# Scores and mixings of two tiles in one burst, every engine ordered by pairs of tiles, and TensorE's program padded

### What does this kernel compute?

```python
def _layernorm(x, axis=-1, eps=1e-05):
    m = jnp.mean(x, axis=axis, keepdims=True)
    v = jnp.var(x, axis=axis, keepdims=True)
    return (x - m) / jnp.sqrt(v + eps)
...
        def proj(W, b):
            y = jnp.einsum('nse,fe->nsf', x, W) + b
            return y.reshape(n, s, h, d).transpose(0, 2, 1, 3)
        Q = proj(Wq, bq)
        K = proj(Wk, bk)
        V = proj(Wv, bv)
        scores = jnp.einsum('nqhd,nkhd->nhqk', Q, K) * scale
        attn = jax.nn.softmax(scores, axis=-1)
        out = jnp.einsum('nhql,nlhd->nqhd', attn, V)
        out = out.reshape(n, s, e)
        return jnp.einsum('nse,fe->nsf', out, Wo) + bo
...
            outs = jnp.zeros_like(t).at[b_ids, tok].add(ao)
            y = t + outs
            mu = jnp.mean(y, axis=-1, keepdims=True)
            var = jnp.var(y, axis=-1, keepdims=True)
            yn = (y - mu) * jax.lax.rsqrt(var + 1e-05) * ln_g + ln_b
...
    x = x + _layernorm(_L0_attn_ref(_layernorm(x, axis=-1), Wq, bq, Wk, bk, Wv, bv, Wo, bo), axis=-1)
    x = x + _layernorm(_L0_ffn_ref(_layernorm(x, axis=-1), attn_mask, Wg, Wq, bq, Wkv, bkv, Wo, bo, ln_g, ln_b), axis=-1)
    return x
```

### What does the change do?

On TensorE a turn of the loop now covers two tiles `a` and `b`: the scores of `a - 2` and `b - 2`, the mixings of `a - 4` and `b - 4`, then the projections of `a` and `b` with the outputs of `a - 4` and `b - 4` between them, and 56 empty instructions in four places. Before the loop 78 of them are put, and in the ending 21 in each of five places. `ps_s` and `ps_o`, of which half was used, now hold one tile in each half. `top`, `total` and `z` get a second buffer. The loops of VectorE, ScalarE, GpSimd and SyncE are rewritten by pairs in the same way, with a consumer of scores or mixings waiting for both tiles, and the order of the start and of the ending is changed on every engine.

```diff
-        top = sb("top", [P, 16, 2])
-        total = sb("total", [P, 16, 2])
+        top = [sb(f"top{i}", [P, 16, 2]) for i in range(2)]
+        total = [sb(f"total{i}", [P, 16, 2]) for i in range(2)]
-        z = sb("z", [P, 2, E])
+        z = sb("z", [P, 2, 2, E])
...
+        def half_of(t):
+            return slice(E // 2 * (t % 2), E // 2 * (t % 2) + E // 2)
+        def both(t):
+            return (t | 1) + 1
...
@@ vector
             def less_top(t):
-                scores = ps_s[:, :, 0:E // 2].rearrange("p r (i k) -> p r i k", k=H)
-                dve.wait_ge(s_ready, t + 1)
+                scores = ps_s[:, :, half_of(t)].rearrange("p r (i k) -> p r i k", k=H)
+                dve.wait_ge(s_ready, both(t))
...
-            for s in range(4, NT - 2):
-                y_in(s - 3)
-                less_top(s - 1)
-                y_stats(s - 3)
-                weigh(s - 1)
-                k_turn(s)
-                p_turn(s - 1)
-                o_low(s - 2)
...
+            for p in range(2, NV - 1):
+                a, b = 2 * p, 2 * p + 1
+                v, u = p - 3, p - 4
+                if pair(v):
+                    y_in(b - 6)
+                    y_stats(b - 6)
+                less_top(a - 2)
+                less_top(b - 2)
+                o_low(a - 4)
+                o_low(b - 4)
+                k_turn(a)
+                weigh(a - 2)
+                weigh(b - 2)
+                q_turn(a)
+                p_turn(a - 2)
+                p_turn(b - 2)
+                if pair(v):
+                    x1_stats(v)
+                k_turn(b)
+                if p + 2 < NV:
+                    x_moments(p + 2)
+                y_in(a - 4)
+                y_stats(a - 4)
+                if pair(u):
+                    z_stats(u)
+                q_turn(b)
+                if pair(v):
+                    z_scale(v)
...
@@ tensor
             def scores(t):
                 pe.wait_ge(qT_done, t + 1)
                 pe.wait_ge(k_moved[t % 2], 4 * DMA * (t // 2 + 1))
-                if t:
+                if t % 2 == 0 and t:
                     pe.wait_ge(sub_done, t)
...
+            def spare(n):
+                for _ in range(n):
+                    nc.tensor.nop(hint='pad', nofuse=True)
...
+            spare(78)
             values(3)
-            output(1)
-            for s in range(4, NT - 2):
-                scores(s - 1)
-                mixed(s - 2)
-                keys(s)
-                queries(s)
-                values(s)
-                output(s - 2)
+            for p in range(2, NV - 1):
+                a, b = 2 * p, 2 * p + 1
+                scores(a - 2)
+                scores(b - 2)
+                mixed(a - 4)
+                mixed(b - 4)
+                keys(a)
+                queries(a)
+                spare(14)
+                values(a)
+                spare(14)
+                keys(b)
+                spare(14)
+                output(a - 4)
+                spare(14)
+                queries(b)
+                values(b)
+                output(b - 4)
...
+            scores(NT - 2)
+            scores(NT - 1)
             mixed(NT - 4)
             mixed(NT - 3)
+            values(NT - 1)
+            output(NT - 5)
             output(NT - 4)
+            output(NT - 3)
             mixed(NT - 2)
+            mixed(NT - 1)
             output(NT - 2)
             output(NT - 1)
```

More of the change, by code:

```diff
@@ L190, in fused, with turns, leans, late @@
         end_o_of = [o_sb[:, 0, 0, :], o_sb[:, 0, 1, :], x_in[1][:, 0, :], x_in[1][:, 1, :]]
-        y_bank = {NT - 3: ps_k[:, :], NT - 2: ps_q[:, :]}
+        y_bank = {END: ps_k[:, :], END + 1: ps_q[:, :], END + 3: ps_v[:, :]}
+        end_by = {END: "ADA", END + 1: "AAA", END + 2: "AAD", END + 3: "ADD"}
+        def turns(t, k):
+            return end_by[t][:"ABC".index(k) + 1].count("A")
+        def leans(t, k):
+            return (end_by[t][0] == "D") + (k == "C" and end_by[t][2] == "D")
+        def late(v):
+            return v >= NV - 4
         def x1_of(t):
@@ L314, in _ @@
             next_x(4)
[L315 to L318, removed]
             load_r(1)
-            for s in range(4, NT - 2):
[L322 to L341, removed]
+            for p in range(2, NV - 1):
+                a, b = 2 * p, 2 * p + 1
+                values_back(a - 2)
+                values_back(b - 2)
+                keys_out(a)
+                if p - 2 >= 2:
+                    sp.wait_ge(x1_done, 2 * (p - 3))
+                    load_r(p - 2)
+                if p + 3 < NV:
+                    next_x(p + 3)
+                if pair(p - 5):
+                    store(p - 5)
+                if p + 2 < NV:
+                    next_xt(p + 2)
+                keys_out(b)
+                if p + 2 < NV:
+                    rows_of(p + 2)
+            values_back(NT - 4)
             values_back(NT - 3)
+            sp.wait_ge(x1_done, 2 * (NV - 4))
+            load_r(NV - 3)
+            store(NV - 6)
+            keys_out(NT - 2)
             sp.wait_ge(x1_done, 2 * (NV - 3))
             load_r(NV - 2)
-            keys_out(NT - 2)
-            sp.wait_ge(x1_done, 2 * (NV - 2))
-            load_r(NV - 1)
+            probs_half_out(NT - 4)
+            store(NV - 5)
+            keys_out(NT - 1)
+            probs_half_out(NT - 3)
             values_back(NT - 2)
-            keys_out(NT - 1)
             store(NV - 4)
@@ L354, in _ @@
             probs_half_out(NT - 1)
+            sp.wait_ge(x1_done, 2 * (NV - 2))
+            load_r(NV - 1)
+            end_store(END + 1)
+            end_store(END)
             store(NV - 3)
-            for t in range(END, NT):
-                end_store(t)
+            end_store(END + 2)
+            end_store(END + 3)
             for i in range(2):
@@ L401, in z_add @@
             def z_add(v, j):
+                if late(v):
+                    pool.wait_ge(z_done, 2 * v + j)
                 pool.wait_ge(zg_done, 2 * v + j + 1)
-                nc.gpsimd.tensor_tensor(z[:, j, :], z[:, j, :], b_row[:, :], ALU.add).then_inc(z_done, 1)
+                nc.gpsimd.tensor_tensor(z[:, v % 2, j, :], z[:, v % 2, j, :], b_row[:, :], ALU.add).then_inc(z_done, 1)
             def out_add(v, j):
+                if late(v):
+                    pool.wait_ge(out_done, 2 * v + j)
                 pool.wait_ge(lnz_done, 2 * v + j + 1)
@@ L464, in _ @@
             x_low(2)
+            x_root(2)
+            x_low(3)
             normalise(0)
[L466 to L467 removed]
             normalise(1)
[L469 to L471 removed]
             x_root(3)
@@ L512, in _ @@
-            root("A", NV - 3)
[L513 to L518, removed]
+            low_o(0)
+            low_o(1)
+            for p in range(2, NV - 1):
+                a, b = 2 * p, 2 * p + 1
+                v, u = p - 3, p - 4
+                x_centre(a + 2)
+                if pair(v):
+                    root("A", v)
+                x_low(b)
+                if pair(u):
+                    if u == 0:
+                        pool.wait_ge(b_loaded, 3 * DMA)
+                    z_add(u, 0)
+                if pair(v):
+                    pool.wait_ge(r_loaded[v % 2], DMA * (v // 2 + 1))
+                    x1_add(v, 0)
+                normalise(a - 2)
+                normalise(b - 2)
+                if pair(v):
+                    x1_add(v, 1)
+                if pair(u):
+                    z_add(u, 1)
+                x_low(a + 2)
+                if pair(v):
+                    root("B", v, 1.0 + EPS, EPS * EPS)
+                if p + 2 < NV:
+                    x_root(p + 2)
+                x_centre(b + 2)
+                if pair(u):
+                    root("C", u)
+                    for j in range(2):
+                        out_add(u, j)
@@ new lines, in _ @@
+            z_add(NV - 5, 0)
+            z_add(NV - 5, 1)
+            x_low(NT - 1)
+            root("A", NV - 4)
+            normalise(NT - 4)
+            pool.wait_ge(r_loaded[(NV - 4) % 2], DMA * ((NV - 4) // 2 + 1))
+            x1_add(NV - 4, 0)
+            x1_add(NV - 4, 1)
+            root("C", NV - 5)
+            normalise(NT - 3)
+            root("B", NV - 4, 1.0 + EPS, EPS * EPS)
+            z_scale(NV - 4, 0)
+            z_scale(NV - 4, 1)
+            root("C", NV - 4)
+            out_add(NV - 4, 0)
@@ L519, in _ @@
+            out_add(NV - 4, 1)
+            normalise(NT - 2)
+            root("A", NV - 3)
+            normalise(NT - 1)
+            pool.wait_ge(r_loaded[(NV - 3) % 2], DMA * ((NV - 3) // 2 + 1))
+            x1_add(NV - 3, 0)
+            end_root_of("A", END)
+            x1_add(NV - 3, 1)
+            end_root_of("A", END + 1)
+            end_x_add(END)
+            end_x_add(END + 1)
             root("B", NV - 3, 1.0 + EPS, EPS * EPS)
-            for j in range(2):
-                out_add(NV - 4, j)
+            end_root_of("B", END, 1.0 + EPS, EPS * EPS)
@@ L522, in _ @@
```

(221 more changed lines are left out.)

243 lines of the change are left out of this document (96 added, 147 removed).

### What does the profiler show before the change?

How to read it: one execution, slowest core, us unless ns; L and a number is a source line. 1 busy time by engine, 2 the same in 40 slices (tenths; PEclk the granted TensorE clock), 3 DMA queues, 4 the chain that set the end, 5 groups by cost and what they waited for, 6 DMA issues and landing times.

```text
span 1686.3 us, 55468 instructions
## 1 busy us (share of the span) xinstructions
PE 1657.2 (98%) x22550; PEld 1320.8 (78%) x22550; DVE 1309.6 (78%) x2455; ACT 855.4 (51%) x1730; POOL 1285.2 (76%) x1303
## 2 busy tenths in 40 slices
PE   8999999999999999999999999999999999999994
PEld 6777887877878778788877877887887887787873
DVE  7687877877877877778778778778787787787777
ACT  4355455555544544554555555445445555555453
POOL 5577877877877778778778778787787787787777
PEclk9999999999999999999999999999999999999997
DMA  7666666666666666666666666666666676666553
GB/s 252 173 172 184 176 169 171 182 178 174 166 188 170 175 175 183 172 179 179 172 170 179 180 175 166 184 175 171 173 186 170 173 187 171 173 168 189 155 139 88
DMA packets 388635, 293.46 MB, mean 174 GB/s; under 512 B 296854, under 2 KB 296854, under 8 KB 388380
## 3 DMA queue, kind: packets, MB, share of 16 engines
q1 hardware_dynamic: 345552, 223.02, 49.8%
q10 hardware_dynamic: 42828, 66.90, 13.2%
HBM read 155.46 MB, written 67.24 MB: 132 GB/s over the span
## 4 chain that ended last, share of the span: by engine, by line
PE 95%; DVE 2%; issue 1%; ACT 1%; POOL 1%; ACTq 1%; DMA 0%; DVEq 0%
PE ps_k L1080 8%; PE ps_y L1160 7%; PE ps_y L1161 7%; PE ps_v L1080 7%; PE ps_y L1164 7%; PE ps_v L1083 7%; PE ps_v L1081 7%; PE ps_q L1080 7%; PE ps_k L1081 7%; PE ps_q L1083 7%; PE ps_k L1083 7%; PE ps_q L1081 7%; PE ps_s L1121 6%; PE ps_o L1140 5%; ACTq L943 0%
## 5 line engine op out<-in xcount | busy, mean ns | idle before, releaser
L910 ACT ACTIVATE q_sb<-ps_q,mr 128x512 f32<-128x512 f32 x127 | 87.5, 689 | 537.6 <-issue 537.6
L403 POOL TENSOR_TENSOR z<-z,b_row 128x512 f32<-128x512 f32 x124 | 187.5, 1533 | 222.7 <-DVE z L679 222.7
L605 DVE STREAM_TRANSPOSE qT<-q_sb 128x512 f32<-128x512 f32 x128 | 137.6, 1075 | 107.4 <-ACT q_sb L910 106.9
L1080 PE MATMUL ps_k<-wk_hi,xT_hi 128*128 128x512 f32 x504 | 212.2, 421 | 0.3 <-issue 0.3
L1160 PE MATMUL ps_y<-wo_hi,oT_hi 128*128 128x512 f32 x504 | 200.3, 397 | 2.1 <-ACT oT_hi L926 1.9
L1161 PE MATMUL ps_y<-wo_lo,oT_hi 128*128 128x512 f32 x504 | 199.7, 396 | 0.0
L1080 PE MATMUL ps_q<-wq_hi,xT_hi 128*128 128x512 f32 x504 | 199.5, 396 | 0.0
L1081 PE MATMUL ps_k<-wk_lo,xT_hi 128*128 128x512 f32 x504 | 199.2, 395 | 0.4 <-issue 0.4
L1080 PE MATMUL ps_v<-wv_hi,xT_hi 128*128 128x512 f32 x504 | 199.4, 396 | 0.0
L383 POOL TENSOR_TENSOR x_t<-x_t,mr_row 128x512 f32<-128x512 f32 x126 | 195.7, 1553 | 4.4 <-ACT mr_row L1005 4.4
L1081 PE MATMUL ps_q<-wq_lo,xT_hi 128*128 128x512 f32 x504 | 198.9, 395 | 0.0
(11 more groups left out here) (189 smaller groups left out, 3721.0 us busy)
## 6 DMA issues: line engine op xcount, KB each, us to landing
x_in<-in_xa SPq DMA_DIRECT2D x64, 512.0 KB, 4.9
x_t<-in_xt SPq DMA_DIRECT2D x64, 512.0 KB, 4.8
k_bd<-kT SPq DMA_DIRECT2D x512, 64.0 KB, 2.4
v_d<-v_tok ACTq DMA_DIRECT2D x128, 256.0 KB, 2.2
v_key<-v_d SPq DMA_DIRECT2D x128, 256.0 KB, 3.9
res<-in_xr SPq DMA_DIRECT2D x64, 512.0 KB, 4.9
p_bd<-pT ACTq DMA_DIRECT2D x508, 64.0 KB, 2.3
out<-o_sb SPq DMA_DIRECT2D x62, 512.0 KB, 2.9
```

The lines of the kernel that those rows point to most:

```text
L403: nc.gpsimd.tensor_tensor(z[:, j, :], z[:, j, :], b_row[:, :], ALU.add).then_inc(z_done, 1)
L605: nc.vector.transpose(qT[t % 2][:, :, :].rearrange("p n h -> p h n"), q_sb[:, :].rearrange("p (h d) -> p h d", d=D)).then_inc(qT_done, 1)
L1080: nc.tensor.matmul(ps, x_hi[:, e, :], w_hi[:, e, :], start=e == 0, stop=False)
```

### How fast was the old version?

| | |
|---|---|
| median of 3 runs | 1690.04 us (1688.67 to 1692.35) |
| the profiled execution, span | 1686.3 us |
| TensorE matmuls, busy | 1657.2 us, 98% |
| TensorE weight loads, busy | 1320.8 us, 78% |
| VectorE, busy | 1309.6 us, 78% |
| ScalarE, busy | 855.4 us, 51% |
| GpSimd, busy | 1285.2 us, 76% |
| mean granted clock of TensorE | 0.994 |

### What did the forecast say?

TensorE was taken to bound the kernel. From 1690 us, 18.6 were subtracted for fewer wide-to-small passages, 3 added for empty instructions and 2 for the end, giving 1676 us, range 1664 to 1706.

### Did it help?

Change in run time: -0.4%.

| | before | changed |
|---|---|---|
| median | 1690.04 us | 1685.33 us (1681.82 to 1687.46, 7 runs) |
| ratio, changed to before | | 0.996, 95% interval 0.9941 to 0.9979 |
| span of the profiled execution | 1686.3 us | 1684.6 us |
| TensorE matmuls, busy | 1657.2 us | 1645.9 us |
| VectorE / GpSimd, busy | 1309.6 / 1285.2 us | 1288.4 / 1283.5 us |

The kernel became faster by 4.7 us by the medians, which is 0.3% and a third of the forecast 14 us; the ratio in the table, an estimate with an interval of its own, puts it at 0.4%. The profiled execution of the changed kernel took 1686.41 us, one of its slower ones, so the two profiled spans differ by only 1.7 us.

What follows compares the result with a forecast made beforehand.

Steps and rivals of the forecast that it cites:

- TensorE sets the pace, the other engines have room: In the loop: TensorE bounds, waiting 0.7 us from 200 to 1500 us; VectorE and GpSimd have about a fifth spare.
- 0.31 us saved per pair by one passage less: TensorE's loop: passing from wide to small matmuls once per pair, not per tile, saves 18.6 us over about 60 pairs.
- Empty instructions cost 0.05 us per pair: TensorE's loop: 56 empty instructions per pair, mostly hidden between wide matmuls, cost 0.05 us, 3 us in all.
- The filling makes the late packet an affair of every pair or of none, and none is the likelier: Merged burst: a pair fills three packets, so starving comes in every pair or none, none likelier; slower overall 0.23.
- The price that it gave for that, 0.8 us per pair: If the next packet is missing in the burst, TensorE starves about 0.8 us per pair less 0.3 saved: 1720 us.
- The end adds 2 us: Ending: two tiles come last together, where the last already waits 2 us and multiplies at half speed; adds 2 us.

### Why the forecast of 14 us was three times too large

**The main cause.** A turn of the loop does a pair of tiles, and the merged burst, the scores and mixings of both tiles in a row, saves in it what was forecast: 0.34 us per pair for one passage less from wide matmuls to small ones and back, 20.7 us in all. Of that 14.3 us are given back because TensorE's instructions come too late, 8.5 in 60 pairs of the loop and 5.8 in its first pair. They come in packets of 256. A burst of 256 small matmuls is 512 instructions in 2.6 us, so a packet within it lasts 1.3 us, while with a boundary in the middle of the burst the packets came 3.5 us apart: 1.15 us until the fetch begins, 1.02 for the fetch, 1.34 until TensorE goes on. Shown directly: with the filling, the empty instructions, left out, so that the boundaries drift through the burst, the kernel took 1836.27 us, and the stall moved by 56 instructions from pair to pair; with the filling kept and the boundaries 64 instructions later it took 1826.45 us, with a stall behind matmul 171 of 256 in every pair; with the burst cut in two, the 60 pairs lost 2.3 us instead of 10.8. The wait in the first pair was there with the burst cut in two as well (2.7 us), so it belongs to the late instructions but not to the merged burst, and its cause is open. The rest is eaten by a longer end. No kernel was run with the boundaries moved so far the other way that the second packet always lands in time; that this would win the 8.5 us is not shown. Here is the account of the two profiled executions, worked out from the starts of their matmuls:

| term | forecast | measured |
|---|---|---|
| 61 pairs with one passage less, shortest period 25.66 to 25.32 us | -18.6 | -20.7 |
| stalls at packet boundaries, 60 pairs: 10.8 us, less the 2.3 of before | 0 | +8.5 |
| first pair, from its first wide matmul to the next pair's: mainly 2.75 us of waiting, 2.9 us at half clock | 0 | +5.8 |
| empty instructions, loop | +3 | 0 |
| TensorE's own start and ending | 0 | -2.4 |
| from the last matmul to the end, 26.4 against 19.2 us | +2 | +7.2 |
| sum | -14 | -1.6 (spans: 1.7) |

These are two single executions; by the medians of all the kernel became 4.7 us faster. The loss in the 60 pairs alone ran from 6.9 to 10.8 us in three executions with the same program for TensorE.

**Point by point.**

- *TensorE sets the pace, the other engines have room.* Right in the loop, where no engine makes TensorE wait; from 200 to 1500 us there is no wait for data at all.
- *0.31 us saved per pair by one passage less.* Right: 0.34 between the shortest periods, and with the passage put back alone (mixings behind the keys) the shortest is 25.66 us again.
- *Empty instructions cost 0.05 us per pair.* Too much: the shortest period is 25.32 us with them and 25.33 with all of them left out. Between wide matmuls 14 are hidden; 78 in one place took 1.5 us.
- *The filling makes the late packet an affair of every pair or of none, and none is the likelier.* This is the step that failed. It was right that the place is the same in every pair and that a burst can starve. The price that it gave for that, 0.8 us per pair and 30 us over the kernel before, rested on no row and was too small: a boundary in the middle of the burst costs 2.4 us per pair, and the two kernels with other boundaries took 137 and 147 us more than the kernel before on the same chip. And it left out the case in between: the boundaries stand where the first packet of the burst is fetched just before it and the second lands just when it is needed, 3.5 us after the burst began. The margin is near zero, so ordinary variation of a fetch, landing at 3.2 to 4.1 us, costs nothing in 16 pairs of 60 and up to 0.49 us in the others. The forecast took the packets' size from the profile's page and never asked how long a fetch takes. Nor did it have a late packet outside the burst, as in the first pair, which cost 5.8 us.
- *The end adds 2 us.* The term was mis-sized: the stretch behind the last matmul grew by 7.2 us, and TensorE's start and ending together gave back 2.4 of them. The wait of 1.9 us and the last multiplication at half clock are gone, but TensorE's ending has two new waits, 0.87 and 1.47 us, with no other engine named for them. The forecast looked at the last tiles' chain and not at what was queued ahead of it. Behind TensorE's last matmul GpSimd had 20.85 us of work left and VectorE 20.50, where it had been 11.18 and 13.53, and the chain that ended last left TensorE 14 us before that matmul and ran along GpSimd. With 4.5 us of GpSimd's work left out there, the stretch shrank by 2.4 us. That the work is left because the layer norms of a pair are now ordered later behind its output is read from the program and not tested.

The Trainium skill, "Runtime: NRT & Kernel Launch", section "Instruction fetch mechanics", says that instructions are refilled in 16 KiB blocks of 256 and that the next one is fetched while the current one executes. The trace agrees: packets of 16,384 bytes, three per 768 instructions, and the two places of a stall, the 140th small matmul and the 12th wide one, 256 instructions apart. The same section holds that the cost of crossing a boundary is mostly hidden, since dispatch is slower than the fill. For wide matmuls that agrees with this trace except in the first pair (2.75 us of waiting), and for the burst it does not: with boundaries inside it, 512 instructions in 2.6 us outran the fetch by up to 3.3 us, and the measurement decides.

The Trainium skill, "Perfetto Trace Analysis", section "Identifying the Most-Contended Engine", calls the busy share of the matmuls a bad measure of how close a kernel is to its peak, because matmuls are pipelined. This case agrees: TensorE is at 98% before and after, and in the changed kernel it hid a loss of 10.8 us, of which the list of waits shows only a small part.

### What carries over to other kernels?

Where short instructions are gathered into a burst, count instructions as well as microseconds: one that holds most of two packets can run dry, and then the place of the packet boundaries decides, here between 1685 and 1826 us for the same work. Measure the pace from start to start at a fixed place in the loop and look at its shortest value, the floor, and at its mean separately: the floor tells what the change saves, the mean above it what it gives back. And when work is put off by a step to feed the engine that sets the pace, add up what is left on the other engines at its last instruction.

### What did the runs show of the hardware that was not expected?

- In the loop a packet fetch takes 0.9 to 2.4 us (16,384 bytes), and TensorE goes on only about 1.5 us after it has landed: 53.14 to 54.57 us at the first burst of the changed kernel, 1.4 to 1.8 us in the pairs that stall in their wide matmuls, 1.14 to 1.59 with a boundary in the middle of the burst.
- In the first pair of the loop the second packet's fetch began 6.2 to 7.0 us after the burst's start instead of about 2.4, in the changed kernel, in the one with less work at the end, in the one with the loads moved and in the one with the burst cut in two, and TensorE waited 2.75, 3.8, 3.1 and 2.7 us. The cause is open. With two loads of 512 KB moved close to the second pair, the fetch there began at 0.9 us after the burst's start instead of about 2.4 before it, and TensorE waited 1.55 us.
- A wait of 2.75 us was followed by half clock in the changed kernel (the granted clock fell at 60.6 us, before TensorE went on at 61.25, and rose at 67.4), and one of 3.8 us in the kernel with less work at the end (60.8 to 67.6 us). None followed 3.08 us in the one with the loads moved, nor 2.7 us in the one with the burst cut in two.
